# A recurrence after a mixture of experts: float32 states kept in two PSUM banks and added sixteen steps at a time

### What is the reference?

```python
# x: 32 sequences x 256 steps x 256 features
x = x + mixture_of_experts(x, cond)     # 1 shared block (512 hidden), top 2 of 8 routed ones (128 hidden)

def step(prev_h, xw):                   # the recurrence, 256 steps, one after the other
    next_h = jnp.tanh(prev_h @ Wh + xw) # prev_h: sequences x 256, Wh: 256 x 256
    return (next_h, next_h)
xW = x @ Wx + b                         # the input of every step
x = x + all next_h                      # h0 = cond
```

### What was edited?

The float32 states no longer go to a tile of 64 steps in SBUF (`h`, two of them) but to two PSUM banks, sixteen steps in each in turn. `state` of ScalarE (now `state_full`) writes there, and both `state_low` and the addition to the tokens read there on VectorE. The additions now take sixteen steps at a time and both halves of the features in one instruction (2x64 columns), three steps after the sixteen are complete, 16 times in all; ScalarE's own wait for the addition at a chunk's first step is gone. The last addition covers 16 steps in place of 8, and so does the last store. Both banks were used for routing earlier in the kernel; the idle matmuls, which wrote to one of them, now write to `up[0]`.

```diff
--- before.py
+++ after.py
@@ -181,10 +181,11 @@
 
 
 
-OUT_SLOTS = (4, 8)
-
-LATE_STEPS = 8
-EARLY_SLOTS = (STEPS - LATE_STEPS + 2, STEPS - LATE_STEPS + 4)
+
+
+GROUP = 16
+GROUPS = STEPS // GROUP
+ADD_SLOT = 3
 
 
 def moe_rnn(nc, x_in, w_in, s_in, b_in, scratch, out):
@@ -222,7 +223,6 @@
         wh_hi = sb("wh_hi", [P, KT * DIM], F16)
         wh_lo = sb("wh_lo", [P, KT * DIM], F16)
         state_parts = [sb(f"state_parts{i}", [P, KT, 2 * SEQS], F16) for i in range(4)]
-        h = [sb(f"h{p}", [P, KT, TOK]) for p in range(2)]
 
         b_raw = sb("b_raw", [LOW_ROW + 1, DIM])
         b_parts = sb("b_parts", [P, DIM], F32R)
@@ -252,6 +252,9 @@
         logit_banks = [rec[0], spare[0], rec[1]]
         turned = spare[1]
         first_gates, later_gates = rec[0], spare[0]
+
+
+        h = [bank_[:, :].rearrange("p (m n) -> p m n", m=KT) for bank_ in (spare[1], spare[0])]
 
         spread = [bank_[:, n * TOK:(n + 1) * TOK] for bank_ in (rec[0], *spare, rec[1])
                   for n in range(2)]
@@ -322,8 +325,10 @@
                 return bank[:, m * TOK + at:m * TOK + at + steps * SEQS]
             return bank[:, 0:KT * TOK].rearrange("p (m n) -> p m n", m=KT)[:, :, at:at + SEQS]
 
-        def state_columns(t):
-            return slice((t % STEPS) * SEQS, (t % STEPS + 1) * SEQS)
+        def state(t, steps=1):
+
+            at = (t % GROUP) * SEQS
+            return h[(t // GROUP) % 2][:, :, at:at + steps * SEQS]
 
         def high_part(t):
 
@@ -376,14 +381,14 @@
 
                     sp.wait_ge(hs_done, (c + 1) * BLOCKS)
                     gates_in(c + 2)
+                sp.wait_ge(out_done, (c + 1) * GROUPS)
                 for k in range(KT):
-                    sp.wait_ge(out_done, c * KT + k + 1)
                     store(c, k, slice(0, TOK))
-            late = TOK - LATE_STEPS * SEQS
+            late = TOK - GROUP * SEQS
+            sp.wait_ge(out_done, CHUNKS * GROUPS - 1)
             for k in range(KT):
-                sp.wait_ge(out_done, (CHUNKS - 1) * KT + k + 1)
                 store(CHUNKS - 1, k, slice(0, late))
-            sp.wait_ge(out_done, CHUNKS * KT + 1)
+            sp.wait_ge(out_done, CHUNKS * GROUPS)
             store(CHUNKS - 1, slice(0, KT), slice(late, TOK))
             sp.wait_ge(out_stored, 16 * (KT * CHUNKS + 1))
 
@@ -641,7 +646,7 @@
                 for c in range(1, CHUNKS):
                     moe(c, t)
                 for _ in range(IDLE_STEPS.count(t)):
-                    mm(spare[0][:, 0:TOK], ones[:, 0:P], ones[:, :], True)
+                    mm(up[0][:, 0:TOK], ones[:, 0:P], ones[:, :], True)
 
 
         @block.scalar
@@ -727,15 +732,11 @@
                     act.wait_ge(first_high_done, t // STEPS + 1)
                 act.activation(high_part(t), z(t), ACT.Tanh, scale=1.0 / Z_SCALE).then_inc(h_hi_done, 1)
 
-            def state(t):
+            def state_full(t):
+
                 if t > 0:
                     act.wait_ge(z_done, t)
-                c = t // STEPS
-                if t % STEPS == 0 and c >= 2:
-
-                    act.wait_ge(out_done, (c - 1) * KT)
-                act.activation(h[c % 2][:, :, state_columns(t)], z(t), ACT.Tanh, scale=1.0 / Z_SCALE
-                               ).then_inc(h_done, 1)
+                act.activation(state(t), z(t), ACT.Tanh, scale=1.0 / Z_SCALE).then_inc(h_done, 1)
 
             act.dma_start(small[:, 0:WH], s_in[:, 0:WH]).then_inc(small_loaded, 16)
 
@@ -764,11 +765,11 @@
                     high_x1(0, n)
             act.wait_ge(input_done, 1)
             state_high(0)
-            state(0)
+            state_full(0)
             state_high(1)
             moe(1, -1)
             for t in range(TIME - 1):
-                state(t + 1)
+                state_full(t + 1)
                 if t + 2 < TIME - 1:
                     state_high(t + 2)
                 for c in range(1, CHUNKS):
@@ -994,18 +995,17 @@
                     if what == "low_x1":
                         low_x1(c, b)
 
-            def add_states(c, ks, a, b):
-
-                dve.wait_ge(h_done, c * STEPS + b)
-                cols = slice(a * SEQS, b * SEQS)
-                dve.tensor_tensor(x1[c % 2][:, ks, cols], x1[c % 2][:, ks, cols], h[c % 2][:, ks, cols], ALU.add
-                                  ).then_inc(out_done, 1)
+            def add_states(n):
+
+                dve.wait_ge(h_done, (n + 1) * GROUP)
+                c, at = n // GROUPS, n % GROUPS * GROUP * SEQS
+                tokens = x1[c % 2][:, :, at:at + GROUP * SEQS]
+                dve.tensor_tensor(tokens, state(n * GROUP, GROUP), tokens, ALU.add).then_inc(out_done, 1)
 
             def state_low(t):
 
                 dve.wait_ge(h_done, t + 1)
-                dve.tensor_tensor(low_part(t), h[(t // STEPS) % 2][:, :, state_columns(t)], high_part(t),
-                                  ALU.subtract).then_inc(h_lo_done, 1)
+                dve.tensor_tensor(low_part(t), state(t), high_part(t), ALU.subtract).then_inc(h_lo_done, 1)
 
             for what, n in map(parted, FIRST_DVE):
                 if what == "pick":
@@ -1042,18 +1042,13 @@
                     low_x1(0, n)
             state_low(0)
             for t in range(TIME - 1):
-                c, s = divmod(t, STEPS)
                 if t + 1 < TIME - 1:
                     state_low(t + 1)
                 for n in range(1, CHUNKS):
                     moe(n, t)
-                if c > 0 and s in OUT_SLOTS:
-                    k = OUT_SLOTS.index(s)
-                    add_states(c - 1, slice(k, k + 1), 0, STEPS)
-                if c == CHUNKS - 1 and s in EARLY_SLOTS:
-                    k = EARLY_SLOTS.index(s)
-                    add_states(c, slice(k, k + 1), 0, STEPS - LATE_STEPS)
-            add_states(CHUNKS - 1, slice(0, KT), STEPS - LATE_STEPS, STEPS)
+                if t >= GROUP and t % GROUP == ADD_SLOT:
+                    add_states(t // GROUP - 1)
+            add_states(TIME // GROUP - 1)
 
 
 def kernel(x, cond_1024, L0_cond_router_w, L0_cond_router_t_w, L0_cond_router_bias, L0_cond_sw1,
```

### What does the profiler show before the change?

The page is one execution under the profiler, slowest core; times in us unless marked ns, Lnnn a source line. Parts: engine busy times, 40 slices in busy tenths (PEclk is TensorE's granted clock), DMA queues, the critical chain, the costliest instruction groups (busy, mean ns, idle before and its releaser), DMA issues.

```text
span 240.9 us, 7569 instructions; the slowest of 8 cores (236.0 to 240.9 us)
## 1 busy us (share of the span) xinstructions
PE 229.2 (95%) x3069; PEld 204.9 (85%) x3069; DVE 112.1 (47%) x461; ACT 110.2 (46%) x646; POOL 17.7 (7%) x24
## 2 busy tenths in 40 slices
PE   6589579999999999999999999999999999999996
PEld 4579479999888888888888888888888888888885
DVE  0389986655545444464544445545444223222222
ACT  2477354425455544545555444455544333333332
POOL 2255740000000000000000000000000000000000
PEclk9758955899999999999999999999999999999999
DMA  6993000005400000016000000100000000000001
GB/s 97 317 334 138 4 0 0 1 7 156 194 3 4 1 3 3 3 43 177 4 4 0 3 3 1 46 3 4 0 4 3 0 24 24 3 0 4 3 1 46
DMA packets 5127, 10.04 MB, mean 42 GB/s; under 512 B 818, under 2 KB 2276, under 8 KB 4708
## 3 DMA queue, kind: packets, MB, share of 16 engines
q1 hardware_dynamic: 4948, 9.47, 12.9%
q10 hardware_dynamic: 144, 0.09, 0.3%
HBM read 8.48 MB, written 1.07 MB: 40 GB/s over the span
## 4 chain that ended last, share of the span: by engine, by line
PE 89%; DVE 4%; DMA 4%; issue 1%; SPq 1%; ACT 0%; DVEq 0%
PE rec L394 33%; PE up L394 23%; PE acc L394 17%; PE spare L394 16%; DMA w_raw<-w_in 4%; SPq L347 1%; DVE hit L856 1%; DVE w_lo L809 1%; DVE hit L854 0%; DVE big L879 0%; DVE second L860 0%; DVE comb L867 0%; DVE hs L947 0%; DVE hs_lo L965 0%; ACT w_hi L653 0%
## 5 line engine op out<-in xcount | busy, mean ns | idle before, releaser
L1007 DVE TENSOR_TENSOR state_parts<-h,state_parts 128x8 f16<-128x8 f32 x255 | 42.5, 166 | 108.1 <-ACT h L737 108.1
L737 ACT ACTIVATE h<-rec 128x8 f32<-128x8 f32 x256 | 45.5, 178 | 100.8 <-PE rec L394 100.8
L394 PE MATMUL rec<-state_parts,wh_hi 128*128 128x8 f16 (+1 forms) x1036 | 65.4, 169 | 0.1
L394 PE MATMUL rec<-state_parts,wh_lo 128*128 128x4 f16 x1020 | 64.5, 168 | 0.0
L394 PEld LDWEIGHTS rec<-state_parts,wh_lo 128*128 128x128 f16 x1020 | 42.2, 96 | 20.1
L394 PE MATMUL spare<-ones 128*128 128x256 f32 x233 | 47.2, 307 | 0.0
L728 ACT ACTIVATE state_parts<-rec 128x8 f16<-128x8 f32 x255 | 43.8, 172 | 1.9 <-PE rec L394 1.9
L394 PEld LDWEIGHTS rec<-state_parts,wh_hi 128*128 128x128 f16 x1036 | 42.7, 96 | 0.3 <-issue 0.3
L394 PE MATMUL up<-x_hi,w_hi 128*128 128x256 f32 x128 | 33.5, 324 | 3.4 <-ACT w_hi L653 3.4
L394 PEld LDWEIGHTS spare<-ones 128*128 128x128 f32 x233 | 32.7, 188 | 0.0
L394 PE MATMUL up<-x_lo,w_hi 128*128 128x256 f32 x128 | 32.6, 316 | 0.0
(11 more groups left out here) (103 smaller groups left out, 182.8 us busy)
## 6 DMA issues: line engine op xcount, KB each, us to landing
w_raw<-w_in SPq DMA_DIRECT2D x14, 256.0 KB, 9.0
gate_bc<-scratch SPq DMA_DIRECT2D x3, 1024.0 KB, 7.2
x<-x_in SPq DMA_DIRECT2D x4, 256.0 KB, 8.2
out<-x SPq DMA_DIRECT2D x6, 128.0 KB, 1.9
w_raw<-w_in SPq DMA_DIRECT2D x2, 128.0 KB, 7.0
small<-s_in SPq DMA_DIRECT2D x1, 256.0 KB, 9.6
out<-x SPq DMA_DIRECT2D x2, 112.0 KB, 1.8
small<-s_in ACTq DMA_DIRECT2D x1, 92.0 KB, 5.9
```

Source lines behind the costliest of these rows:

```text
L394: return pe.matmul(dst, w, v, start=start, stop=stop, skip_group_check=True)
L737: act.activation(h[c % 2][:, :, state_columns(t)], z(t), ACT.Tanh, scale=1.0 / Z_SCALE).then_inc(h_done, 1)
L1007: dve.tensor_tensor(low_part(t), h[(t // STEPS) % 2][:, :, state_columns(t)], high_part(t), ALU.subtract).then_inc(h_lo_done, 1)
```

### How long did it take before?

| | before |
|---|---|
| time, median of 3 runs | 242.88 us |
| slowest core's span in the profiled execution | 240.9 us |
| spans of the 8 cores in it | 236.0 to 240.9 us |
| TensorE (PE) busy | 229.2 us, 95% |
| VectorE (DVE) busy | 112.1 us, 47% |
| ScalarE (ACT) busy | 110.2 us, 46% |
| the float32 tanh, 256 times | first start at 52.2 us, last start at 238.5 us, 171 / 178 / 179 ns (least, median, most) |
| its idle time before, and what ended it | 100.8 us, PE |
| VectorE's idle time before the low part, and what ended it | 108.1 us, the float32 tanh |
| adding the states: 6 of 128x256, 2 of 128x224, 1 of 128x64 | 417, 383 and 225 ns each |
| last store, issue | at 238.94 us |
| granted clock of TensorE from 62 us on | 1.00 |

### What happened to the run time?

Faster: a run takes 1.3% less time than it did.

The changed kernel took 239.68 us, the median of 4 runs (239.25 to 240.42); the kernel before took 243.0 us beside it (242.36 to 243.98). The ratio is 0.9866, with a 95% interval of 0.9839 to 0.9893: 1.3% faster. Of all the runs that this document tells of one is left out: a run of the kernel after with a matmul added to each step took 248.5 us, with four cores of one die at a granted clock of 0.83 to 0.84, where its other run had 0.95 to 0.99.

The account below looks back on a forecast made before the run. The prediction took the kernel, where the change acts, to be bound by the latency of one step, not an engine's room. Its terms summed as 242.9 - 5.1 + 0.9, about 238.7 us, range 235.0 to 242.6.

Parts of the forecast that it names:

- Bound by the latency of a step: In the recurrence: a step of 0.73 us is set by tanh, subtraction, high-weight matmuls and their gaps, not an engine's room.
- ScalarE's shorter write: The float32 tanh writing PSUM instead of SBUF: estimated 20 to 30 ns less than 178.
- VectorE's part: The subtraction reading PSUM: costs no more than from SBUF, 160 ns against 0.17 us; with ScalarE's write 25 to 35 ns saved.
- the prediction's way to a slower kernel: Gap before the subtraction grows 0.025 us, tanh gains only 10 ns: step 15 ns longer, time 247; slower by over 0.3%: 0.15.
- The second path as a cap at about 20 ns: Float16 tanh and low-weight matmuls beside the float32 path: slack 0.02 to 0.03 us, letting about 20 ns of saving through.
- The additions, up to 1 us lost: Sixteen 128-column additions, about 0.28 us each, fit VectorE's 0.56 idle except beside a 0.42 expert operation: at most 1 us lost.
- The end: After the recurrence: the longer last addition and store cost about 0.2 us.
- The sum: Whole kernel: 242.9 - 5.1 + 0.9, about 238.7 us; faster by over 0.3% given 0.74.

### Why was the prediction right, and where it was off?

**The main cause.** The change made the kernel faster, 243.0 to 239.68 us, because ScalarE's float32 tanh takes 162 ns when it writes PSUM and took 178 when it wrote SBUF. It stands on the path that sets the length of nearly all of the 255 steps, and the median step went from 726 to 710.5 ns. With the states put back into SBUF and all else of the change kept, the tanh was at 177 to 178 ns again, the step at 726 ns and the time at 242.88 us against 242.78 of the kernel before, a ratio of 1.0001 (0.9982 to 1.0019).

**Bound by the latency of a step: right.** The prediction held that the length of a step is set by a loop of waits (tanh, subtraction, high-weight matmuls, next tanh) and not by how much work an engine has room for. The five parts add up to 726 ns before and 710 after. With three of the four low-weight matmuls left out the median step moved by only 2 ns, from 710.5 to 708.5.

**ScalarE's shorter write, estimated at 20 to 30 ns: too high.** It measured 16 ns (178 to 162). No row stood behind the estimate, and this is the term of the sum that was mis-sized. The Trainium skill ("ScalarE: Activation LUTs", section "Step-by-step: what each stage is for") calls PSUM the destination of lower latency for ScalarE, and the trace agrees in the direction. The Trainium skill ("Perfetto Trace Analysis", section "Optimizing Scalar/DVE Operations") puts ScalarE's data-access overhead for one instruction at about 93 ns on SBUF and 51 on PSUM, and VectorE's at about 60 and 125, as engine-busy times, with about twice that in the profiled length. The differences are 42 and 65 ns. Here, where ScalarE reads PSUM in both kernels, moving its destination alone shortened the profiled instruction by 16 ns, and moving one of VectorE's operands lengthened it by nothing (167 ns before and after). For such a move the measurement decides.

**VectorE's part, 25 to 35 ns together with ScalarE's: off by the whole of it.** The prediction compared 160 ns (a tensor_tensor with a PSUM operand and 16 columns) with 0.17 us of the subtraction and counted some 5 ns as saved. The subtraction took 167 ns before and after, and the gap between the tanh's end and its start stayed at 32 ns. The comparison was of two different instructions, one of which writes float32 and one float16. It showed rightly that PSUM costs VectorE no more, but not that it costs less. The same 32 ns settle the prediction's way to a slower kernel, a gap grown by 25 ns: it did not come.

**The second path as a cap at about 20 ns: the path is there, but it has more slack.** The second path goes from the float16 tanh over the low-weight matmuls to the same high-weight ones. (That tanh belongs to the next step's state and reads a sum that still lacks its last terms; VectorE's subtraction later takes up the difference. TensorE must wait for it before it adds to that sum.) The prediction gave it 20 to 30 ns of slack and let about 20 ns of the saving through. Its reading of the rows was near: up to the first high-weight matmul the low-weight ones need 114 ns of the 133 measured, a slack of 19. But the loss begins only at the second high-weight matmul, which starts 39 ns after the first when the group waits for VectorE and 25 ns after it when the group follows the low-weight matmuls directly. Counted there, the slack was 33 ns before and 16 after. The test was one more matmul in the low-weight group, 25 ns: it cost nothing on the kernel before and 8.5 ns a step on the kernel after. So all of ScalarE's 16 ns came through. That the estimate of 20 lay near the measured 15.5 is luck: two errors partly cancel, too much saved, then too much cut off.

**The additions, up to 1 us lost: too cautious.** An addition of 128 columns takes 283 ns (estimated 0.28) and fits. Kept with the states in SBUF, the new additions changed nothing (ratio 1.0001, the recurrence 186.27 us against 186.29). In the kernel after seven of the sixteen share their step with a 256-column operation of VectorE, and each of these steps is within 2 ns of the median. VectorE in one such step and the next, timeline of the kernel after:

```profile
136.47 0.17 DVE L1008 TENSOR_TENSOR state_parts<-spare,state_parts 128x8 f16<-128x8 f32 x1 [0.23 <-ACT spare L739]
136.55 0.42 DVE L982 TENSOR_TENSOR x_lo<-x,x_hi 128x256 fp32r<-128x256 f32 x1
...
136.89 0.29 DVE L1003 TENSOR_TENSOR x<-spare,x 128x128 f32<-128x128 f32 x1
...
137.18 0.17 DVE L1008 TENSOR_TENSOR state_parts<-spare,state_parts 128x8 f16<-128x8 f32 x1
```

The three follow each other without a pause, and the subtraction still starts 0.71 us after the last one, a full step. What ate 0.3 us of the gain is elsewhere. The ten steps behind the first give TensorE four large matmuls and not three, and are bound by its room: 769 ns before, 767 after, so 10 x 13.5 = 0.14 us of the gain did not come there. With three low-weight matmuls fewer they took 722 ns. (DMA is not quiet in all of the recurrence: from 56 to 64 us of the kernel before its engines are 61 to 100% busy. The wait that ends before each float32 tanh is still one for TensorE.) The rest is eight steps, about 20 to 55 ns above the median, where the kernel before has five of about 20 to 50. Three are the changes of chunk. In two the subtraction starts 76 and 95 ns after the tanh and not 32, behind two of VectorE's long operations. In three TensorE starts the high-weight matmuls 91 to 99 ns after VectorE's end and not 57; what holds it there was not tested. The end costs 0.13 us more (the estimate was 0.2).

**The sum.** It was 242.9 - 5.1 + 0.9 = 238.7; the 0.9 is not the 1 and 0.2 that the prediction named as the most for the additions and the end. In the measured terms it is 255 x 15.5 ns = 3.95 us less, 0.3 given back within the recurrence and 0.13 at the end, 3.5 us in all. The measured difference of the medians is 3.3 us.

### What carries over to other kernels?

In a loop bound by latency, take each part of the step in single nanoseconds, add the parts up, and look for the instruction on the loop whose destination can be changed: moving a small ScalarE result to PSUM was worth 16 ns for each time around, and VectorE read it there for the same price. Slack counts where two paths meet, and an interval between two instructions need not show it: here they met one matmul later than the timeline suggested, and 2 ns of visible slack were 16. The way to measure slack is to add work of known length to the path and see how much comes through. A change that bundles a faster memory with a new schedule should be split: here the schedule, which needed the most edits, was only what let the states fit the two banks beside it; in the recurrence it neither gained nor lost time (186.27 us against 186.29).

### What did the runs show of the hardware that was not expected?

- Taking four matmuls away made a step 74 ns longer. When two waits stand ahead of one weight load, one becomes an instruction of TensorE's queue (51 ns). The first matmul then starts 146 ns after VectorE's end; with each wait on a weight load of its own it is 57 ns. One low-weight matmul between the waits is enough (57 ns again).
- A group of four small matmuls whose first weight load waits takes longer than one that follows others without a pause. From the first high-weight matmul to the next float32 tanh it is 292 ns with the wait and 278 ns when the group follows the low-weight ones directly, as with a fifth low-weight matmul added to the kernel after. The second matmul of such a waiting group starts 38 to 39 ns after the first, the others 25 ns apart. Where the wait for VectorE had become an instruction of its own (the point above) the second came 25 ns after the first too, and the group took 278 ns; but its first matmul started 31 ns after its weight load, where it is 4 in the waiting group.
- ScalarE starts the float16 tanh 74 ns after the float32 one, and this did not move when the first one's write went to PSUM and ended 16 ns earlier.
